# Opening stage of a three-layer block: x before weights, three row buffers, another split of the normalising

### What is the reference?

```python
def _layernorm(x, eps=1e-5):
    m = jnp.mean(x, axis=-1, keepdims=True)
    v = jnp.var(x, axis=-1, keepdims=True)
    return (x - m) / jnp.sqrt(v + eps)

def ffn(x):      # x @ w.T, all 4096 x 4096; groups of 128 inputs share a scale and a zero
    w = (qweight * scales + scaled_zeros).reshape(4096, 4096)
    return jnp.einsum('bsi,oi->bso', x, w) + ffn_bias

def attn(x):     # a block of 32 x 32 weights counts where its mask has any one
    w = weight with the blocks that are off set to 0
    return jnp.einsum('bsk,nk->bsn', x, w) + attn_bias

x = x + 0.5 * ffn(layernorm(x))      # layer 0
x = x + attn(layernorm(x))           # layer 1
x = x + 0.5 * ffn(layernorm(x))      # layer 2
```

### What was edited?

The first slabs' loads wait for x: scales and slabs 0 to 3 for the second quarter of tile 0, slabs 4 to 7 for all of tile 1. `U[1]`, which held the ninth slab, becomes a third row buffer in layer 0, and eight slabs are held instead of nine. ScalarE normalises quarters 0, 1 and 3 of each tile and VectorE quarter 2 (before: 0 and 1, and 2 and 3). VectorE scales all slabs, none before tile 1, and GpSimd none. TensorE transposes all four quarters of a tile first, and then does its matmuls with held slabs.

```diff
-HEAD = 9
-POOL_PREP = (3, 5, 7)
-READY = (4, 6, 8, 9, 9, 9, 9, 9)
+READY = (0, 2, 4, 6, 7, 8, 8, 8)
...
-    buf = ring + [U[1]]
+    rows = xnb + [U[1]]
...
+    def row_buf(ln, n):
+        N = 16 * ln + n
+        return rows[N % 3] if ln < 2 else xnb[N % 2]
...
 ScalarE, per tile
             apply(ln, n)
             apply(ln, n + 1)
-            for k in range(4):
+            copy_out(ln, n)
+            apply(ln, n + 3)
+            for k in range(1, 4):
                 copy_out(ln, n + k)
...
 GpSimd
+        g.wait_ge(sX[0][1], 16)
         load_sz(0, 0)
         for s in range(4):
             load(s)
-        g.wait_ge(sX[0][3], 16)
-        for s in range(4, HEAD):
+        g.wait_ge(sX[1][3], 16)
+        for s in range(4, RING):
             load(s)
-        for s in POOL_PREP:
-            prep(s)
-        for i in range(8):
-            add_bias(0, i)
...
 TensorE, per tile
             transposes(ln, n)
+            transposes(ln, n + 1)
+            if t == 7:
+                for s in range(2):
+                    head(s, 6)
+            transposes(ln, n + 2)
+            if t == 7:
+                for s in range(2, RING):
+                    head(s, 6)
+            transposes(ln, n + 3)
             if t:
                 for s in range(READY[t - 1], READY[t]):
                     for u in range(t):
                         head(s, u)
-            transposes(ln, n + 1)
-            if t < 6:
-                for s in range(min(4, READY[t])):
-                    head(s, t)
-                transposes(ln, n + 2)
-                for s in range(4, min(8, READY[t])):
+            if t != 6:
+                for s in range(READY[t]):
                     head(s, t)
-                transposes(ln, n + 3)
-                for s in range(8, READY[t]):
-                    head(s, t)
...
 VectorE
-        prep(0)
-        prep(1)
         for t in range(8):
             for c in range(8):
                 x_stats(t, c)
-                if t and c in (3, 5):
-                    apply(t - 1, 2 + c // 4)
+                if t and c == 3:
+                    apply(t - 1, 2)
             aggregate(t // 4, (t,))
-            if t < 4:
-                prep((2, 4, 6, 8)[t])
+            if t:
+                for s in range(READY[t - 1], READY[t]):
+                    prep(s)
             scales(t // 4, (t,))
```

More of the change, by code:

```diff
@@ L31 @@
 LA = 4
-HEAD = 9
-SLOT = [s if s < HEAD else s - HEAD if s < 16 else s % RING for s in range(NS)]
-PREV = [max([r for r in range(s) if SLOT[r] == SLOT[s]], default=None) for s in range(NS)]
-USE = [sum(1 for r in range(s + 1) if SLOT[r] == SLOT[s]) for s in range(NS)]
-POOL_PREP = (3, 5, 7)
-READY = (4, 6, 8, 9, 9, 9, 9, 9)
+READY = (0, 2, 4, 6, 7, 8, 8, 8)
 EV = {}
@@ L121, in build_nc @@
     sX = [[sem(f"sX{t}_{c}") for c in range(4)] for t in range(8)]
-    sW = [sem(f"sW{i}") for i in range(HEAD)]
+    sW = [sem(f"sW{i}") for i in range(RING)]
     sSZ = [sem(f"sSZ{i}") for i in range(2)]
@@ L142, in build_nc @@
     vPrep = sem("vPrep")
-    gMul = sem("gMul")
-    gPrep = sem("gPrep")
     tSlab = sem("tSlab")
@@ L166, in slab_ready @@
     def slab_ready(eng, s):
[L168 to L172, removed]
+        eng.wait_ge(vPrep, s + 1)
     def ln_tile(ln, n):
         return 4 * (ln % 2) + n // 4, n % 4, 16 * ln + n
+    def row_buf(ln, n):
+        N = 16 * ln + n
+        return rows[N % 3] if ln < 2 else xnb[N % 2]
     def tr_bank(ln, n):
@@ L186, in applied @@
         t, k, N = ln_tile(ln, n)
-        if ln < 2 and k >= 2:
-            eng.wait_ge(vApp, 2 * t + k - 1)
+        if ln < 2 and k == 2:
+            eng.wait_ge(vApp, t + 1)
         else:
-            eng.wait_ge(aApp, 2 * t + k + 1 if ln < 2 else N - 15)
+            eng.wait_ge(aApp, 3 * t + min(k, 2) + 1 if ln < 2 else N - 7)
     def copied(eng, ln, n):
@@ L263, in apply @@
                 a.wait_ge(vNmi, fin_no(ln, n // 4) + 1)
-            if N >= 2:
+            if ln < 2 and N >= 3:
+                a.wait_ge(tTr, N - 2)
+            if ln >= 2:
                 a.wait_ge(tTr, N - 1)
@@ L268, in apply @@
                 a.wait_ge(vRed, 64)
-            a.activation(xnb[N % 2][:], res(t, 1024 * k, 1024), AF.Identity,
+            a.activation(row_buf(ln, n)[:], res(t, 1024 * k, 1024), AF.Identity,
                          bias=nmi[:, t:t + 1], scale=istd[:, t:t + 1]).then_inc(aApp, 1)
@@ L313, in load_sz @@
             elif og == 1:
-                slab_done(g, HEAD - 1)
+                g.wait_ge(tTr, 32)
             g.dma_start(out=U[og % 2][:], in_=szl[og]).then_inc(sSZ[og % 2], 16)
@@ L320, in load @@
             layer, og, _ = PASSES[s // 16]
-            if PREV[s] is not None:
-                slab_done(g, PREV[s])
+            if s >= RING:
+                slab_done(g, s - RING)
             src = wl if layer == 1 else ql
[L324 to L335, removed]
+            g.dma_start(out=ring[s % RING][:], in_=src[16 * og + s % 16]).then_inc(sW[s % RING], 16)
         def add_bias(p, i):
@@ L344, in add_bias @@
                     g.wait_ge(gHalf, halved(p))
-            for k in ((1, 3) if layer == 0 else (3,)):
+            for k in ((2, 3) if layer == 0 else (3,)):
                 applied(g, 2 * layer + t // 4, 4 * (t % 4) + k)
@@ L352, in pool_prog @@
             load(s)
-        g.wait_ge(sX[0][3], 16)
-        for s in range(4, HEAD):
+        g.wait_ge(sX[1][3], 16)
+        for s in range(4, RING):
             load(s)
-        for s in POOL_PREP:
-            prep(s)
-        for i in range(8):
-            add_bias(0, i)
         for p, (layer, og, tiles) in enumerate(PASSES):
-            for j in range(1 if p == 0 else 0, 16):
+            for j in range(16):
                 load(16 * p + j + RING)
-                if j == (9 if p == 0 else 2) and p + 1 < NP:
+                if j == 2 and p + 1 < NP:
                     nl, no, _ = PASSES[p + 1]
@@ L366, in pool_prog @@
                         load_sz(nl, no)
-                if p and 4 <= j < 4 + len(tiles):
+                if 4 <= j < 4 + len(tiles):
                     add_bias(p, j - 4)
@@ L393, in transposes @@
                 ins = t_.transpose(psT[:, 1024 * b + 128 * m:1024 * b + 128 * (m + 1)],
-                                   xnb[N % 2][:, 128 * m:128 * (m + 1)], idn_sb[:])
+                                   row_buf(ln, n)[:, 128 * m:128 * (m + 1)], idn_sb[:])
             ins.then_inc(tTr, 1)
@@ L403, in pair @@
                                 xnT[:, D * t + 128 * kt:D * t + 128 * (kt + 1)],
-                                buf[SLOT[s]][:, 512 * kk:512 * (kk + 1)],
+                                ring[s % RING][:, 512 * kk:512 * (kk + 1)],
                                 start=(kt == 0), stop=(kt == 31))
@@ L443, in pe_prog @@
                         head(s, u)
-            transposes(ln, n + 1)
-            if t < 6:
-                for s in range(min(4, READY[t])):
+            if t != 6:
+                for s in range(READY[t]):
                     head(s, t)
-                transposes(ln, n + 2)
-                for s in range(4, min(8, READY[t])):
-                    head(s, t)
-                transposes(ln, n + 3)
-                for s in range(8, READY[t]):
-                    head(s, t)
[L454 to L468, removed]
+        for j in range(RING, 16):
             slab(0, j)
@@ L486, in dve_prog @@
         for s in range(NS):
-            if PASSES[s // 16][0] != 1 and s not in POOL_PREP:
+            if PASSES[s // 16][0] != 1:
                 mul_no[s] = len(mul_no) + 1
@@ L495, in prep @@
             j = s % 16
-            w = buf[SLOT[s]]
-            v.wait_ge(sW[SLOT[s]], 16 * USE[s])
+            w = ring[s % RING]
+            v.wait_ge(sW[s % RING], 16 * (s // RING + 1))
             if layer == 1:
@@ L550, in scales @@
                 applied(v, ln - 2, 15)
-                applied(v, ln - 2, 13)
+                applied(v, ln - 2, 14)
             v.reciprocal(istd[:, t0:t0 + nt], std[:, t0:t0 + nt]).then_inc(vIs, 1)
@@ L560, in apply @@
             v.wait_ge(vNmi, t + 1)
-            v.wait_ge(tTr, 4 * t + k - 1)
-            v.tensor_scalar(xnb[k % 2][:], res(t, 1024 * k, 1024), mv[:, 2 * t:2 * t + 1],
+            if 4 * t + k >= 3:
+                v.wait_ge(tTr, 4 * t + k - 2)
+            v.tensor_scalar(row_buf(ln, n)[:], res(t, 1024 * k, 1024), mv[:, 2 * t:2 * t + 1],
                             istd[:, t:t + 1], ALU.subtract, ALU.mult).then_inc(vApp, 1)
@@ L611, in dve_prog @@
                 x_stats(t, c)
-                if t and c in (3, 5):
-                    apply(t - 1, 2 + c // 4)
+                if t and c == 3:
+                    apply(t - 1, 2)
             aggregate(t // 4, (t,))
-            if t < 4:
-                prep((2, 4, 6, 8)[t])
+            if t:
+                for s in range(READY[t - 1], READY[t]):
+                    prep(s)
             scales(t // 4, (t,))
         apply(7, 2)
-        apply(7, 3)
```

(2 more changed lines are left out.)

### What did one profiled run look like?

How to read it: one execution, slowest core, us unless ns; L and a number is a source line. 1 busy time by engine, 2 the same in 40 slices (tenths; PEclk the granted TensorE clock), 3 DMA queues, 4 the chain that set the end, 5 groups by cost and what they waited for, 6 DMA issues and landing times.

```text
span 1504.3 us, 20194 instructions; the slowest of 8 cores (1489.7 to 1504.3 us)
## 1 busy us (share of the span) xinstructions
PE 1395.0 (93%) x6775; PEld 653.6 (43%) x6912; DVE 982.0 (65%) x1276; ACT 162.4 (11%) x158; POOL 542.0 (36%) x684
## 2 busy tenths in 40 slices
PE   1668999999999898999999999988889999999999
PEld 0333444444444355444444444444434444444444
DVE  5755777887987976544545545667785765655664
ACT  2560000000000167000000000036400000000000
POOL 4122433433433433342342243433334324424423
PEclk9879999999999899999999999999999999999999
DMA  9704344554554467855555555684462552553452
GB/s 283 242 1 123 92 123 140 154 154 140 155 151 133 119 108 111 127 83 79 85 83 78 83 82 76 106 129 115 129 156 80 148 147 71 146 147 96 129 141 77
DMA packets 95428, 181.33 MB, mean 121 GB/s; under 512 B 10720, under 2 KB 11872, under 8 KB 95328
## 3 DMA queue, kind: packets, MB, share of 16 engines
q0 software_dynamic: 66816, 121.66, 38.1%
q1 hardware_dynamic: 14688, 33.20, 8.3%
q10 hardware_dynamic: 13824, 25.17, 5.5%
HBM read 171.47 MB, written 16.91 MB: 125 GB/s over the span
## 4 chain that ended last, share of the span: by engine, by line
PE 84%; DVE 5%; issue 5%; DMA 3%; ACT 2%; DVEq 0%; POOL 0%; ACTq 0%; POOLq 0%
PE ps L402 82%; PE psT L393 3%; DVE ring L508 2%; DMA ring<-ql 2%; ACT xnb L269 1%; DMA ring<-wl 1%; DVE stats L528 1%; DVE R L522 0%; DVE ring L511 0%; DVE R L520 0%; DVE nmi L554 0%; DVE mv L543 0%; ACT xnT L275 0%; ACT std L257 0%; DVE xnT L568 0%
## 5 line engine op out<-in xcount | busy, mean ns | idle before, releaser
L402 PE MATMUL ps<-ring,xnT 128*128 128x512 bf16 x5992 | 1346.9, 383 | 24.0 <-DVE ring L511 9.4
L402 PEld LDWEIGHTS ps<-ring,xnT 128*128 128x128 bf16 x6128 | 601.3, 99 | 739.9 <-issue 47.0
L324 POOL DMA_DIRECT2D ring<-ql x287 | 157.0, 548 | 554.9 <-PE ps L402 527.6
L508 DVE TENSOR_TENSOR ring<-ring,U 128x1024 bf16<-128x1024 bf16 x284 | 225.3, 793 | 150.3 <-DMA ring<-ql 144.0
L511 DVE TENSOR_TENSOR ring<-ring,U 128x1024 bf16<-128x1024 bf16 x284 | 278.5, 981 | 30.3 <-DVE ring L508 0.9
L502 DVE TENSOR_TENSOR ring<-ring,U 128x1024 bf16<-128x1024 bf16 x160 | 175.4, 1105 | 156.0 <-DMA ring<-wl 155.9
L348 POOL TENSOR_TENSOR R<-R,bias 128x512 f32<-128x512 f32 x192 | 249.1, 1299 | 36.5 <-DVE xnb L562 28.5
L324 POOL DMA_DIRECT2D ring<-wl x160 | 87.1, 544 | 308.9 <-PE ps L402 306.7
L393 PE MATMUL psT<-idn_sb,xnb 128*128 128x128 bf16 x768 | 64.5, 234 | 81.9 <-ACT xnb L269 76.1
L522 DVE SCALAR_TENSOR_TENSOR R<-ps,R 128x512 f32<-128x512 f32 x128 | 79.3, 683 | 87.4 <-PE ps L402 87.3
L528 DVE BATCH_NORM_STATS2 stats<-R 128x6 f32<-128x512 f32 x192 | 127.5, 684 | 0.0
(11 more groups left out here) (17 smaller groups left out, 35.6 us busy)
## 6 DMA issues: line engine op xcount, KB each, us to landing
ring<-ql POOLq DMA_DIRECT2D x287, 256.0 KB, 2.7
ring<-wl POOLq DMA_DIRECT2D x160, 256.0 KB, 4.0
R<-x_in SPq DMA_DIRECT2D x32, 512.0 KB, 22.4
mb<-mask ACTq DMA_DIRECT2D x64, 256.0 KB, 3.0
y<-R SPq DMA_DIRECT2D x32, 256.0 KB, 4.2
y<-R ACTq DMA_DIRECT2D x32, 256.0 KB, 5.6
bias<-fb SPq DMA_DIRECT2D x18, 256.0 KB, 6.4
U<-szl POOLq DMA_DIRECT2D x16, 256.0 KB, 4.4
```

Of the source, the lines that this page charges most:

```text
L324: g.dma_start(out=buf[SLOT[s]][:], in_=src[16 * og + s % 16]).then_inc(sW[SLOT[s]], 16)
L402: ins = t_.matmul(ps[:, 512 * t:512 * (t + 1)], xnT[:, D * t + 128 * kt:D * t + 128 * (kt + 1)], buf[SLOT[s]][:, 512 * kk:512 * (kk + 1)], ...
L508: v.tensor_tensor(w3, w3, bass.AP(U[og % 2], 0, [[1024, 128], [0, 2], [1, 512]]), ALU.mult).then_inc(vMul, 1)
```

### How fast was the old version?

| | before |
|---|---|
| time, median of 3 runs | 1504.66 us |
| the profiled execution's own time | 1505.85 us |
| its span on the slowest core | 1504.3 us |
| TensorE matmul busy | 1395.0 us (93%) |
| VectorE busy | 982.0 us (65%) |
| ScalarE busy | 162.4 us (11%) |
| GpSimd busy | 542.0 us (36%) |
| TensorE busy, 70 to 110 us of the span | 5.25, 6.45, 6.95, 6.15 of each 10 us |

### What did the forecast say?

The opening stage's loop through ScalarE, VectorE and TensorE was taken to bound the gain, TensorE being nearly full afterwards: 12 + 10.2 - 3.5 = 18.7 us off, giving 1486 us, range 1474 to 1497 us.

### What happened to the run time?

Faster: a run takes 0.94% less time than it did.

The changed kernel takes 1491.31 us (median), the kernel before 1505.93 us beside it: a ratio of 0.9906, 95% interval 0.9889 to 0.9923. That is about 14 us less. Two of the five runs of each kernel, about 90 us slower or more, are left out of the ratio. The profiled execution took 1491.31 us.

The account below looks back on a forecast made before the run.

Parts of the forecast that it names:

- The mechanism: Opening stage: each turn holds TensorE's held-slab matmuls, because ScalarE's last copy waits for transposes queued behind them; no separate size.
- 12 us come off: First tile: with x ahead of the weights its scales are ready at about 16 us instead of 27.96 us.
- a first turn of 11.5 us: Opening stage, first of seven turns: 11.5 us instead of the 9.2 us estimated per turn, because x tile 1 must arrive.
- 9.2 us a turn: Opening stage: 7.7 us of ScalarE applies and copies plus deviation and hand-overs; seven turns 66.7 us, not 76.9 us.
- The way in which the kernel might have ended slower: Opening stage: next tile's transposes wait behind matmuls in one piece of 7 us or more; turn 13 us, time about 1510 us.
- 444 ns: Opening stage, TensorE: the length given for each held-slab matmul, in the piece of 7 us or more after the transposes.
- The end of the stage stays: From the last tile's scales to the first slab after the held ones: still 17 us, with its refill wait.
- the sixteen matmuls of the slab no longer held: After the opening stage: one slab less is held, so its matmuls come back later and return 3.5 us.
- 12 + 10.2 - 3.5 = 18.7 us: Whole gain: first tile plus seven turns, less the returning matmuls, all on the path since TensorE is nearly full afterwards.
- GpSimd's slabs: Opening stage: the slabs GpSimd scaled move to VectorE, which has room; no size given.

### Why was the prediction right in the time, and wrong in terms of its sum?

A tile's scales, below, are what VectorE makes of its statistics and of its deviation (a square root on ScalarE), so that the tile can be normalised; a turn is the time from one tile's scales to the next tile's.

**The main cause is TensorE's order.** The kernel became about 14 us faster (1491.31 us, ratio 0.9906), and the largest part of that comes from the matmuls with held slabs no longer standing between a tile's transposes. With that order alone put back in the changed kernel, for tiles 0 to 5, the time rose to 1498.14 us (ratio 0.9954, interval 0.9938 to 0.9971), the last tile's scales came at 92.3 us instead of 86.7 us, and in the turn read from its trace three of ScalarE's four copies waited again for transposes behind matmuls. With early weights in both kernels, the same order is worth 7.2 us at the last tile (96.5 to 89.3 us) and a ratio of 0.9971 to 0.9931. That is the largest step of the four into which the runs split the change, some 40% of the gain (7.2 of 17.8 us at the last scales), and the only one whose times are clear of the noise. The mechanism was forecast: that ScalarE's last copy, and so the next tile's deviation, waits for matmuls.

**Failed step: "12 us come off" at the first tile, as the largest gain of the sum.** The first scales did come early, at 15.4 us (forecast 16 us; 25.3 us before, as means of the cores). The cause that was named, VectorE waiting first in line for a slab, is only part of it. With the weights of the changed kernel loaded early again the first scales came at 18.8 us, and with slabs 0 and 1 also scaled ahead of the statistics at 22.7 us. The last 2.6 us fit a slab that the kernel before scales between tile 0's statistics and its scales, which then start 3.0 us behind the deviation, and 0.4 us in the changed kernel. And the lead is not carried to the end. With the early weights and the two slabs put back, the first scales came 7.3 us later, the second tile's 4.2 us and the last 2.6 us later, and the time was 1494.43 us. With x first as a single further change to the kernel before, nine us at the first tile were worth 1.9 us at the last. The prediction allowed for a first turn of 11.5 us, because x must arrive, and it took 11.8 us; where slabs 0 and 1 were done beforehand and x lay ready it took 8.7 us. But x is the smaller part of this difference: 2.2 of the 3.1 us are slabs 0 and 1, which VectorE now scales between the second tile's statistics and its scales. Where the lead of 4.2 us falls to 2.6 us in the later turns was not followed.

**Mis-sized term: "9.2 us a turn".** The six turns after the first were to take 55.2 us and took 59.5 us on the mean of the cores: 9.4, 9.7, 8.4, then 11.4, 10.0 and 10.7 us. The way in which the kernel might have ended slower, transposes of the next tile waiting behind the matmuls of the last in one piece, came true in part: the last three turns. In one of them 23 matmuls in one piece took 7.03 us and ScalarE waited 3.06 us for the transposes behind them. (The 444 ns that the prediction gives for a matmul there are the length of one record, and records overlap: 107 of them were busy for 32.2 us, 0.30 us each. A piece of 7 us takes 23 of them, not 16.) With half of these matmuls left out the three turns took 8.3 to 8.6 us, the six together 54.5 us, the last scales came at 81.9 us, and the kernel took 1486.69 us. The half that was left out thus costs the changed kernel about 3.8 us (0.9906 less 0.9881, of 1505 us).

**"The end of the stage stays": nearly, and a new wait behind it.** From the last scales to the first slab after the held ones it is 18.8 us instead of 17.8 us. From there to the first eviction, where VectorE takes the pass's first finished sums out of PSUM, it is 28.0 us instead of 23.2 us; the sixteen matmuls of the slab no longer held are an estimated 3.5 to 3.7 us of these 4.8 us (forecast 3.5 us; 3.6 us by its own row of 15 in 3.40 us). The rest goes with a wait of 1.0 us on the mean, up to 2.35 us, for a slab whose scaling takes 4.19 us on VectorE on the slowest core. GpSimd now adds the first pass's biases just then, between the loads; before, it did that earlier, beside the loop. All seven kernels with the late biases have the longer stretch, 27.3 to 28.0 us, and the three with early ones 23.2 to 23.5 us; but these also hold nine slabs, and the biases alone were not moved, so this cause is read from the trace and not shown by a run.

**The sum.** On the means: 10.0 us at the first scales, 7.8 us in the turns, 0.9 us back at the end of the stage, 4.8 us back to the first eviction, and 1.5 us gained later that were not followed: 13.6 us of span, where 12 + 10.2 - 3.5 = 18.7 us were forecast. The direction and the range (1474 to 1497 us) held.

**GpSimd's slabs** were called no more than work for which VectorE has room, with no term in the sum. VectorE is far from full on the average, but in the changed kernel it scales slabs between a tile's statistics and its scales: the second, third and fourth tile's scales start 2.53, 0.95 and 1.58 us behind ScalarE's deviation (means of the cores), and 0.37 us behind it where no slab stands between. No run moved these slabs behind the scales, so what that costs at the end is not shown. Taken from GpSimd alone in the kernel before, the slabs gave 3.0 us at the last scales and 1503.32 us (ratio 0.9985, interval up to 1.0000); given back to it in the changed kernel, 1491.89 us, no difference.

### What carries over to other kernels?

Look for the loop that one tile closes through several in-order engines, and take out of it all work that nobody in the loop waits for; here that order was worth more than starting the first tile 10 us sooner. A lead at the head of a stream is worth only what the next tiles leave of it: look whether the second tile's input is there, and what else its engine does before it can start. Work taken out of a loop still stands on its engine, so ask what of the next turn queues behind it, and where work moved off the loop (the biases here) lands instead.

### What did the runs show of the hardware that was not expected?

Some of VectorE's operations stretch beside GpSimd's: in the kernel before a 128x1 operation that elsewhere takes 0.16 us took 1.80 us (26.15 to 27.95 us) and ended with GpSimd's addition (25.55 + 2.38 = 27.93 us). The Trainium skill, "SBUF — State Buffer", section "SBUF: two separate sides", says that the two engines share a port pair, which one of them holds as an exclusive lock for a whole instruction; VectorE's operations with two inputs in SBUF are among those that need it, against a GpSimd operation that reads SBUF, as here. This pair of rows agrees. In the changed kernel the slab's scaling of 0.69 us took 4.19 us, from 107.90 to 112.09 us, and outlasted two of GpSimd's additions (to 109.12 us and 109.64 to 110.91 us). It ended within a third (from 111.44 us), which took 1.77 us instead of 1.27 us: here the wait did not end with the first of GpSimd's operations.

TensorE's held-slab matmuls can begin at the lower of its two clock levels. Three stretches of the changed kernel, from its windows (us, busy times of the engines, granted clock as PEclk, DMA share, GB/s):

```profile
48.00:52.00 4.00, 2.75 (x30) 1.84 (x28) 4.00 (x8) 3.61 (x5) 0.00 (x0) 1.00 0.98 304
53.00:57.00 4.00, 3.86 (x18) 1.72 (x19) 2.90 (x7) 3.29 (x5) 0.00 (x0) 0.63 1.03 341
57.00:60.00 3.00, 2.95 (x13) 1.33 (x13) 3.00 (x6) 1.09 (x1) 0.00 (x0) 0.93 1.01 315
```

From 48 to 52 us TensorE was busy for 2.75 of 4.00 us at 1.00, which is 2.4 GHz. After a further wait of 1.43 us for a copy (51.71 to 53.14 us) it was granted 0.63, mostly 1.2 GHz, and 12 matmuls took 4.28 us (0.36 us each); then 0.93, mostly 2.4 GHz, and 11 took 2.54 us (0.23 us each). So the matmuls that hold up the next tile's transposes are long partly because of the lower clock: at 0.23 us each the 12 would have taken 2.8 us, by this estimate. That TensorE's waits brought the lower clock fits this order of events, but no run shows it.
